# Reordering the end of the first phase of a transformer decoder layer, from its last step to the routed experts

## The chip, the cores and the metric

The kernel runs on one core of one Trainium2 chip. The metric is device microseconds of one execution, the median of three runs. The engines are TensorE (PE in the rows, PEld for its weight loads), VectorE (DVE), ScalarE (ACT), GpSimd (POOL) and SyncE (SP), each with an instruction queue of its own that it works off in order; they wait for one another by semaphores.

## The reference, cut to what matters

One pre-norm decoder layer in float32 on 32 sequences of 64 tokens, 256 wide. Three residual blocks follow one another:

```python
x = x + attn(layernorm(x))            # 16 query heads share one key head and one value head; the value rows serve as queries
x = x + xattn(layernorm(x), ctx, pos) # 32 heads of 8, queries and keys turned by an axial rotary embedding
x = x + ffn(layernorm(x))             # 16 experts of width 176 and a shared expert of width 352

# inside ffn, for each token:
scores = softmax(xt @ gate_w.T)                          # 16 experts in 4 groups
# the two groups with the highest maxima stay, then the four best experts; their scores are scaled to sum 1
out = sum(cw[:, e] * (swiglu(xt @ up[e].T) @ down[e].T) for e in range(16))
out = out + swiglu(xt @ shared_up.T) @ shared_down.T
```

## The kernel before, in words

The 2048 tokens are 16 tiles (T) of 128 rows, two sequences each. The first phase is a software pipeline over tiles, written out step by step: in step n, tile a = n has its self-attention, b = n - 1 its cross-attention's scores, c = n - 2 their weighted sum and projection, d = n - 3 its expert weights, and tile n - 4 its shared expert and its scatter. `loop1` runs 16 such steps; what is still open for tiles 12 to 15 (T - 4 to T - 1) comes behind it in an order written out by hand for each engine (ScalarE L700 to L721, VectorE L1199 to L1286, TensorE L1623 to L1699, GpSimd L480 to L487). An engine has no freedom: what stands behind a waiting instruction in its list waits too.

For a tile these are the pieces that the change moves. Residual of self-attention (`x1`, L1123) and its normalisation (`ln_stats`, `ln_aggregate`, `rsqrt` on ScalarE, `ln_step1` to `ln_step4`, giving xn2). TensorE turns xn2, ScalarE copies it out (`queries_in`), TensorE makes the queries (L1452), VectorE rotates them (`rope`, L1186 to L1194, and `queries_sum`, L1016), TensorE turns them, ScalarE copies (`rotated_queries`), and with the masked keys (`rotated_keys`: rotation on VectorE, sum on GpSimd L477, turn, four copies on ScalarE) come the scores (L1380). VectorE takes their maxima (`maxima`, L1177, two halves), splits them into two bfloat16 parts (`maxima_high`, `maxima_low`), TensorE turns these (`maxima_T`), ScalarE copies them (`less`), TensorE computes the scores a second time, turned (L1356), and subtracts the maxima (L1365), ScalarE exponentiates (`probabilities`), TensorE sums the values with them (`av`, L1341; the values come from `values`, L1473, copied by ScalarE), VectorE turns, divides and turns back (`weighted_sum`), TensorE projects (`cross_project`, L1468), VectorE adds the residual (`cross_out`, giving x2) and normalises again (xn3, kept in `xrow`). TensorE turns xn3, ScalarE copies it out in the loop (`normalised_in`), VectorE for two tiles behind the loop (`gate_in`, L1077). TensorE multiplies by the gate (`gate_of`, L1446), VectorE and ScalarE choose the experts (`gate_shift`, `exp_gate`, `best_groups`, `top_values`, `top_experts`, `weigh_experts`).

The slots of a tile's rows among its experts' rows need a running count over tiles: `places` (TensorE, L1482), `positions`, `slots` (ending in the write of `sloti`, L937) and `count` (VectorE). `scatter` (GpSimd, L458) then sends the tile's rows to the experts' regions in memory in four indirect transfers; `token` writes a token number into a row buffer and waits until the tile three before has been scattered. The shared expert of a tile is `shared_gate` and `shared_lift` (TensorE, 12 matmuls each, L1418), `shared_silu` (ScalarE, L586, which needs another function table than the exponentials: loads L706 to L719), `shared_product` (VectorE, L945), `shared_down` (TensorE, L1440), `shared_sum` (VectorE, L949). Its three buffers are single, so each tile's pieces wait for the tile before.

Behind the last slots VectorE works out which expert each routed tile belongs to (`then`, L1256 to L1278), TensorE turns that table (L1695, L1696) and VectorE copies it out (L1280). SyncE waits for this table and for all scatters and loads the first eight routed tiles (L364 to L371). TensorE waits for the table and for the last shared sum (`xs_done`) and turns the first of them (L1704 to L1711, by L1331). From there the second phase runs 79 routed tiles of 128 rows; GpSimd adds each tile's result to memory (L498).

Accumulator memory has eight banks: four for the scores (SB[0] to SB[3]) and B4 to B7. In the part behind the loop tile 12's shared expert uses B7 and B5, the later ones SB[0] to SB[2].

Of the kernel before, what the change touches and what calls it, by code (L numbers as in the profile page):

```python
# [24 lines left out]
P = 128  # L25
D = 256
# [33 lines left out]
def decoder_kernel(nc, x, ctxT, pos, wk, wv, bk, bv, wo, bo, xwq, xwk, xwv, xwout, xbout, gate, upw, downw,  # L60
                   supw, sdownw, identity, identity_b, head_mask, inject_rows, before, rope_freq, region_base, iota_e,
                   token_ids, pad_rows, tile_ids, ones_f, ones_b, out):
    with ExitStack() as ctx:
# [219 lines left out]
        def gate_bank(t):  # L283

            return B7 if t == INLOOP else SB[0]

        def lift_bank(t):

            return B5 if t == INLOOP else SB[1]

        def down_bank(t):

            return B5 if t <= INLOOP else SB[2]
# [119 lines left out]
        def _(pool):  # L413
# [98 lines left out]
        def _(act):  # L512
# [75 lines left out]
            def values(t):  # L588
# [51 lines left out]
            def step(n, live):  # L640
# [106 lines left out]
        def _(dve):  # L747
# [326 lines left out]
            def gate_in(c):  # L1074

                dve.wait_ge(S["xn3Tp_done"], c + 1)
                dve.tensor_copy(tile_of(xn3T_all, c), B6[:, 0:D]).then_inc(S["xn3T_ev"], 1)  # L1077

            def step(n, live):
# [39 lines left out]
                if live(0):  # L1119
# [54 lines left out]

            def maxima(t, h):
# [23 lines left out]
            gate_shift(T - 3)  # L1199
            slots(T - 4)  # L1200
# [21 lines left out]
            gate_shift(T - 2)  # L1222
# [3 lines left out]
            count(T - 3)  # L1226
            cross_out(T - 1)
# [19 lines left out]
            slots(T - 1)  # L1247
            tn = [0]
# [33 lines left out]
            dve.tensor_copy(tail_i[:], tail_f[:]).then_inc(S["tail_done"], 1)  # L1282
            shared_product(T - 2)
# [40 lines left out]
        def _(pe):  # L1324
# [164 lines left out]
            def step(n, live):  # L1489
# [89 lines left out]
                if live(1):  # L1579
# [5 lines left out]
                    values()  # L1585
# [240 lines left out]
```

## Time and profile before

| | us |
|---|---|
| median of three runs (lowest, highest) | 563.37 (563.13, 565.45) |
| the profiled execution's own time | 564.47 |
| its span, first to last instruction | 562.6 |
| TensorE busy in the span | 489.3 (87%) |
| TensorE weight loads | 378.3 (67%) |
| VectorE busy | 339.0 (60%) |
| ScalarE busy | 269.7 (48%) |
| GpSimd busy | 224.5 (40%) |

Times inside the span are microseconds from its start. Busy shares are means over stages with different limits: the part that the change touches lies between about 278 and 336 us, the routed tiles behind it. A matmul in float32 appears as several instructions, and matmuls are pipelined, so a row of TensorE overlaps the next by a little. In a timeline a bracket behind a row gives the idle time of the engine ahead of it and what ended it.

### The profile page before, as it was taken

To read this page: it belongs to the slowest core of one execution; us is meant where nothing else is said; L and a number is where in the kernel's file an instruction comes from. 1 tells how busy PE (TensorE), PEld (TensorE's weight loads), DVE (VectorE), ACT (ScalarE), POOL (GpSimd) and SP (SyncE) were. 2 spreads that over 40 slices of the span, in tenths; PEclk is the share of its full clock that TensorE was granted. 3 is DMA by queue.
4 is the path that set the end of the run, shared out by engine and by line. 5 is a ranking of instruction groups with operands and counts; after the bars stand their busy time and mean duration, and the time that the engine had idled before them with its cause. 6 is when DMAs were issued, how large, how long until landed. Compare 5 with 4: busy or idle time off the path is not lost.

```text
span 562.6 us, 15285 instructions
## 1 busy us (share of the span) xinstructions
PE 489.3 (87%) x4995; PEld 378.3 (67%) x4996; DVE 339.0 (60%) x1264; ACT 269.7 (48%) x763; POOL 224.5 (40%) x220
## 2 busy tenths in 40 slices
PE   2577799999999999999988669999999999999920
PEld 2355578877878888788767546777777777777710
DVE  3677788888888888888868832333333333333325
ACT  4244656668666687666746203333333344333400
POOL 1111023443223442233330533656666566666630
PEclk9989799999999999999979969999999999999975
DMA  6920123123232232231370134888767666666579
GB/s 215 241 82 12 58 69 105 64 90 109 79 99 70 81 108 94 85 105 54 99 244 5 65 99 78 155 159 148 118 108 114 104 112 105 107 106 108 84 160 326
DMA packets 56779, 62.22 MB, mean 111 GB/s; under 512 B 7664, under 2 KB 51088, under 8 KB 56720
## 3 DMA queue, kind: packets, MB, share of 16 engines
q1 hardware_dynamic: 39984, 39.95, 24.4%
q0 software_dynamic: 14448, 19.31, 20.7%
q10 hardware_dynamic: 2288, 2.18, 1.2%
q8 instruction: 36, 0.59, 0.5%
q14 instruction: 23, 0.19, 0.1%
HBM read 33.18 MB, written 28.23 MB: 109 GB/s over the span
## 4 chain that ended last, share of the span: by engine, by line
PE 76%; DVE 9%; ACT 7%; DMA 4%; issue 2%; SPq 1%; DVEq 0%; POOLq 0%; ACTq 0%
PE scores L1716 17%; PE scores L1725 12%; PE scores L1418 7%; PE bank L1331 6%; PE scores L1356 5%; PE bank L1440 3%; PE bank L1341 3%; PE scores L1380 3%; PE bank L1407 3%; PE scores L1732 3%; PE bank L1452 3%; PE bank L1388 2%; ACT probT L578 2%; PE bank L1468 2%; DVE mS L1177 2%
## 5 line engine op out<-in xcount | busy, mean ns | idle before, releaser
L1716 PE MATMUL scores<-up_s,xn1T 128*128 x316 | 106.6, 460 | 0.7 <-ACT xn1T L726 0.7
L498 POOL DMA_INDIRECT acc<-yspace,xspace x40 | 62.2, 1555 | 58.3 <-DVE yspace L1298 34.3
L1725 PE MATMUL scores<-down_s,xn2T 88*128 x316 | 82.3, 382 | 0.6 <-ACT xn2T L734 0.6
L1293 DVE TENSOR_TENSOR xn<-xn,scores 128x176 f32<-128x176 f32 x79 | 26.7, 337 | 90.7 <-ACT xn L730 90.7
L498 POOL DMA_INDIRECT acc<-yspace,probT x39 | 60.6, 1554 | 31.2 <-DVE yspace L1298 18.9
L1716 PEld LDWEIGHTS scores<-up_s,xn1T 128*128 128x128 f32 x316 | 53.7, 190 | 17.6 <-issue 0.9
L458 POOL DMA_INDIRECT routed<-xrow,sloti x44 | 43.1, 979 | 38.0 <-DVE sloti L937 27.9
L1725 PEld LDWEIGHTS scores<-down_s,xn2T 88*128 88x128 f32 x316 | 53.7, 190 | 6.2 <-issue 0.8
L734 ACT ACTIVATE xn2T<-scores 88x256 f32<-88x256 f32 x79 | 30.0, 380 | 56.8 <-PE scores L1732 56.8
L730 ACT ACTIVATE xn<-scores 128x176 f32<-128x176 f32 x79 | 25.1, 317 | 64.6 <-PE scores L1716 64.6
L477 POOL TENSOR_TENSOR kr<-kr,ks 128x256 f32<-128x256 f32 x16 | 11.6, 727 | 100.3 <-DVE ks L1194 100.3
L1418 PE MATMUL scores<-xn3T_all,sup_s 128*128 128x128 f32 x360 | 45.9, 281 | 0.0
L1418 PEld LDWEIGHTS scores<-xn3T_all,sup_s 128*128 128x128 f32 x360 | 45.0, 197 | 0.8
L1177 DVE TENSOR_REDUCE mS<-scores 128x16 f32<-128x1024 f32 x32 | 38.7, 1219 | 10.0 <-PE scores L1380 10.0
L526 ACT ACTIVATE lnv<-mv 128x1 f32<-128x1 f32 x32 | 6.5, 203 | 70.2 <-DVE mv L751 68.9
L1356 PEld LDWEIGHTS scores<-qT,kblk 32*128 32x128 f32 x1024 | 30.1, 187 | 7.5 <-DVE mS L1177 7.5
L726 ACT ACTIVATE xn1T<-bank 128x256 f32<-128x256 f32 x79 | 30.4, 384 | 8.1 <-PE bank L1331 7.8
L1298 DVE TENSOR_SCALAR yspace<-scores,xspace 128x256 f32<-128x256 f32 x40 | 19.3, 484 | 24.2 <-PE scores L1725 24.2
L1356 PE MATMUL scores<-qT,kblk 32*128 32x64 f32 x1024 | 32.3, 273 | 1.9 <-DVE mS L1177 1.7
L1298 DVE TENSOR_SCALAR yspace<-scores,probT 128x256 f32<-128x256 f32 x39 | 18.9, 484 | 23.1 <-PE scores L1725 23.1
L578 ACT ACTIVATE probT<-scores 128x1024 f32<-128x1024 f32 x32 | 31.3, 1045 | 1.1 <-PE scores L1365 1.1
L458 POOL DMA_INDIRECT routed<-prob,sloti x20 | 19.8, 989 | 29.4 <-DVE sloti L937 24.8
(235 smaller groups left out, 1020.3 us busy)
## 6 DMA issues: line engine op xcount, KB each, us to landing
up_s<-in_upw SPq DMA_DIRECT2D x16, 352.0 KB
xspace<-routed SPq DMA_DIRECT2D x40, 136.5 KB, 2.4
probT<-routed SPq DMA_DIRECT2D x39, 136.5 KB, 2.6
acc<-zeros SPq DMA_DIRECT2D x34, 128.0 KB, 3.1
down_s<-in_downw SPq DMA_DIRECT2D x16, 176.0 KB
routed<-pad SPq DMA_DIRECT2D x17, 136.5 KB, 3.1
xn3T_all<-acc SPq DMA_DIRECT2D x4, 512.0 KB, 6.4
out<-xres SPq DMA_DIRECT2D x4, 512.0 KB, 4.2
```

Source lines behind the costliest of these rows:

```text
L458: pool.indirect_dma_start(routed, bass.IndirectOffsetOnAxis(ap=sloti[t % 3][:, k:k + 1], axis=0), xrow[t % 3], None).then_inc(S[f"scattere ...
L498: pool.indirect_dma_start(acc[k % 2], bass.IndirectOffsetOnAxis(ap=xg[k][:, D:D + 1].bitcast(I32), axis=0), y[k], None, compute_op=ALU.add ...
L578: act.activation(probT_flat[:, 1024 * h:1024 * h + 1024], scores[:, 1024 * h:1024 * h + 1024], ACT.Exp, scale=XSCALE).then_inc(S["prob_don ...
L726: act.activation(xgT[:], B4[:, 0:D], ACT.Copy).then_inc(S["xgT_ev"], 1)
L734: act.activation(aT.rearrange("p c q -> p (c q)"), SB[2][0:HALF_I, 0:2 * P], ACT.Copy).then_inc(S["aT_ev"], 1)
L1177: dve.reduce_max(mS[:, 2 * h:2 * h + 2, :], scores[:, 1024 * h:1024 * h + 1024] .rearrange("p (r h k) -> p r h k", r=2, k=SEQ), AX.X).then ...
L1298: dve.tensor_scalar(y[k], SB[1 + 2 * (k % 2)][:, 0:D], xg[k][:, bass.ds(e + (D + 1), 1)], None, ALU.mult).then_inc(S["y_done"], 1)
L1331: last = pe.transpose(bank[:, h * P:h * P + P], src[:, h * P:h * P + P], ident[:])
L1356: last = pe.matmul(SB[r_][:, o:o + SEQ], kblk[g, f, s_, 2 * j:2 * j + 2, :].rearrange("p h k -> p (h k)"), qT[g, f, q], start=f == 0 and j ...
L1418: last = pe.matmul(bank[:, j * P:j * P + P], sup_s[:, h, v, j * P:j * P + P], xn3T_all[:, t, h * P:h * P + P], start=h == 0, stop=h == 1)
L1716: last = pe.matmul(SB[0][:, 0:2 * INTER], xgT[:, h * P:h * P + P], up_s[:, bass.ds(e, 1), h, :].rearrange("p a n -> p (a n)"), start=h == ...
L1725: last = pe.matmul(SB[1 + 2 * (k % 2)][:, 0:D], aT[:, h, :], down_s[:, bass.ds(e, 1), h, :].rearrange("p a n -> p (a n)"), start=h == 0, s ...
```

## The change

The second half of step 15 and everything behind the loop is written in another order on TensorE, VectorE, ScalarE and GpSimd. In that half step VectorE writes xn2 of tile 15 ahead of tile 13's normalisation, the rotation of the keys and tile 12's expert weights (`last_half`); TensorE leaves the turn of tile 13's rows and tile 12's places to the part behind the loop; ScalarE does the values and the maxima earlier and leaves the exponentials and the rows to later. Behind the loop tile 15's queries come first, the shared expert of tile 12 comes behind all attention, and that of tile 13 is split around the last slots: its product and its way down stand behind them, with the lift of tile 14 and the gate of tile 15, ahead of the table's two matmuls on TensorE. Tile 12's positions, slots, count and scatter come later than before. The gates' logits of tiles 13 to 15 and the rows of tile 13 go to B5, the values of tile 15 to B4, and tile 12's shared expert to SB[0] to SB[2]. ScalarE copies all turned rows out (`gate_in` is gone), and one pair of table loads is gone. In the diff, indents are cut, and of TensorE's waits only the new ones stand.

```diff
 def gate_bank(t):
-    return B7 if t == INLOOP else SB[0]
+    return SB[0]
 def lift_bank(t):
-    return B5 if t == INLOOP else SB[1]
+    return SB[1]
+def weights_bank(t):
+    return B6 if t < T - 3 else B5
+def values_bank(t):
+    return B5 if t < T - 1 else B4
+def rows_bank(t):
+    return B5 if t == T - 3 else B6
 def down_bank(t):
-    return B5 if t <= INLOOP else SB[2]
+    return B5 if t < INLOOP else SB[2]
...
 loop1(pool, step)
-scatter(T - 4)
 next_xbout(T - 1)
 token(T - 3)
 token(T - 2)
+scatter(T - 4)
+scatter(T - 3)
 token(T - 1)
-scatter(T - 3)
 scatter(T - 2)
 scatter(T - 1)
...
-    act.activation(tile_of(xn3T_all, t), B6[:, 0:D], ACT.Copy).then_inc(S["xn3T_ev"], 1)
+    act.activation(tile_of(xn3T_all, t), rows_bank(t)[:, 0:D], ACT.Copy).then_inc(S["xn3T_ev"], 1)
...
+    if not more(n):
+        rsqrt(1, a)
+        values(b)
+        less(b)
+        rsqrt(2, c)
+        return
...
 loop1(act, step)
+queries_in(T - 1)
+probabilities(T - 2, 0)
 probabilities(T - 2, 1)
 rotated_keys(T - 1)
-queries_in(T - 1)
+rotated_queries(T - 1)
+normalised_in(T - 3)
+values(T - 1)
 exp_gate(T - 3)
-rotated_queries(T - 1)
-values(T - 1)
+rsqrt(2, T - 2)
+less(T - 1)
+probabilities(T - 1, 0)
+probabilities(T - 1, 1)
+normalised_in(T - 2)
 act.preload_act_table_set("silu_and_others")
 shared_silu(T - 4)
 act.preload_act_table_set("natural_log_exp_and_others")
-less(T - 1)
-rsqrt(2, T - 2)
-probabilities(T - 1, 0)
-probabilities(T - 1, 1)
 exp_gate(T - 2)
+rsqrt(2, T - 1)
+normalised_in(T - 1)
+exp_gate(T - 1)
 act.preload_act_table_set("silu_and_others")
 shared_silu(T - 3)
-act.preload_act_table_set("natural_log_exp_and_others")
-rsqrt(2, T - 1)
-exp_gate(T - 1)
-act.preload_act_table_set("silu_and_others")
 shared_silu(T - 2)
 shared_silu(T - 1)
...
-def gate_in(c):
-    dve.wait_ge(S["xn3Tp_done"], c + 1)
-    dve.tensor_copy(tile_of(xn3T_all, c), B6[:, 0:D]).then_inc(S["xn3T_ev"], 1)
...
+    if not more(n):
+        last_half(a, b, c, d)
+        return
...
+def last_half(a, b, c, d):
+    dve.wait_ge(S["x1_done"], a + 1)
+    ln_stats(1, a)
+    ln_aggregate(1, a)
+    maxima(b, 0)
+    shared_sum(early(a))
+    maxima(b, 1)
+    cross_out(c)
+    maxima_high(b)
+    maxima_low(b)
+    ln_step1(1, a)
+    ln_step2(1, a)
+    ln_step3(1, a)
+    ln_step4(1, a, xn2, "xn2_done")
+    dve.wait_ge(S["x2_done"], c + 1)
+    ln_stats(2, c)
+    ln_aggregate(2, c)
+    dve.wait_ge(S["kp_done"], a + 1)
+    for part in rope(B7, kr, ks, a, "ks_done"):
+        part()
+    top_values(d)
+    top_experts(d)
+    weigh_experts(d, c)
...
 loop1(dve, step)
-gate_shift(T - 3)
-slots(T - 4)
 dve.wait_ge(S["q_done"], T)
 for part in rope(B6, qr, qs, T - 1, "qs_done"):
     part()
...
 maxima(T - 1, 1)
 maxima_high(T - 1)
 maxima_low(T - 1)
-shared_product(T - 4)
+gate_shift(T - 3)
+positions(T - 4)
 cross_out(T - 2)
+slots(T - 4)
+count(T - 4)
 dve.wait_ge(S["x2_done"], T - 1)
 ln_stats(2, T - 2)
 ln_aggregate(2, T - 2)
-count(T - 4)
 best_groups(T - 3, 2, T - 2)
-gate_in(T - 2)
 top_values(T - 3)
 top_experts(T - 3)
-shared_sum(T - 4)
 weigh_experts(T - 3)
-gate_shift(T - 2)
 weighted_sum(T - 1)
 positions(T - 3)
 slots(T - 3)
 count(T - 3)
+gate_shift(T - 2)
 cross_out(T - 1)
 dve.wait_ge(S["x2_done"], T)
 ln_stats(2, T - 1)
 ln_aggregate(2, T - 1)
-shared_product(T - 3)
+shared_product(T - 4)
 best_groups(T - 2, 2, T - 1)
-gate_in(T - 1)
 top_values(T - 2)
 top_experts(T - 2)
 weigh_experts(T - 2)
 gate_shift(T - 1)
-shared_sum(T - 3)
 positions(T - 2)
 slots(T - 2)
 count(T - 2)
+shared_sum(T - 4)
 best_groups(T - 1)
 top_values(T - 1)
 top_experts(T - 1)
 weigh_experts(T - 1)
 positions(T - 1)
 slots(T - 1)
+shared_product(T - 3)
...
 dve.tensor_copy(tabT[:].rearrange("a b t -> a (b t)"), B5[0:1, 0:2 * P]).then_inc(S["tab_done"], 1)
 then(dve.tensor_tensor(tail_f[:], cnt[0:1, :], base_e[0:1, :], op=ALU.add))
 dve.tensor_copy(tail_i[:], tail_f[:]).then_inc(S["tail_done"], 1)
+shared_sum(T - 3)
 shared_product(T - 2)
 shared_sum(T - 2)
 shared_product(T - 1)
...
+    if not more(n):
+        return
...
 L = T - 1
+pe.wait_ge(S["xn2_done"], T)
+pe.wait_ge(S["mT_ev"], L)
+transpose2(B6, xn2).then_inc(S["xn2Tp_done"], 1)
+pe.wait_ge(S["xn2T_ev"], T)
+queries()
+pe.wait_ge(S["ks_done"], T)
+rotated_keys(L)
+pe.wait_ge(S["vblk_ev"], 4 * L)
+pe.wait_ge(S["o2T_ev"], L - 1)
+pe.wait_ge(S["prob_done"], 2 * L - 1)
+av(0)
+pe.wait_ge(S["prob_done"], 2 * L)
+av(1).then_inc(S["av_done"], 1)
+pe.wait_ge(S["xn3_done"], L - 1)
+transpose2(rows_bank(L - 2), xrow[(L - 2) % 3]).then_inc(S["xn3Tp_done"], 1)
+rotated_queries(L)
+pe.wait_ge(S["qT_ev"], T)
+pe.wait_ge(S["kblk_done"], 4 * T)
+scores_of().then_inc(S["s_done"], 1)
 gate_of(L - 2)
-av(0)
-values()
-rotated_keys(L)
-transpose2(B6, xn2).then_inc(S["xn2Tp_done"], 1)
-av(1).then_inc(S["av_done"], 1)
-queries()
-shared_gate(L - 3)
-rotated_queries(L)
-scores_of().then_inc(S["s_done"], 1)
-shared_lift(L - 3)
+pe.wait_ge(S["sel_done"], L - 2)
+pe.wait_ge(S["macc_done"], L - 3)
+places(L - 3)
 cross_project()
+pe.wait_ge(S["ctxV_in"], 16 * T)
+values(L)
 turned_scores_of().then_inc(S["turned_done"], 1)
 maxima_T()
-shared_down(L - 3)
 for half in range(2):
     less_maxima(half).then_inc(S["inj_done"], 1)
-transpose2(B6, xrow[(T - 2) % 3]).then_inc(S["xn3Tp_done"], 1)
+pe.wait_ge(S["vblk_ev"], 4 * T)
 av(0)
 av(1).then_inc(S["av_done"], 1)
+pe.wait_ge(S["xn3_done"], L)
+transpose2(rows_bank(L - 1), xrow[(L - 1) % 3]).then_inc(S["xn3Tp_done"], 1)
+shared_gate(L - 3)
+pe.wait_ge(S["sel_done"], L - 1)
+pe.wait_ge(S["macc_done"], L - 2)
+pe.wait_ge(S["slotE_done"], L - 2)
+places(L - 2)
+pe.wait_ge(S["lsh_done"], L - 1)
 gate_of(L - 1)
+pe.wait_ge(S["o2T_ev"], T)
+cross_project()
+shared_lift(L - 3)
 shared_gate(L - 2)
-places(L - 2)
-shared_lift(L - 2)
-cross_project()
-shared_down(L - 2)
-transpose2(B6, xrow[(T - 1) % 3]).then_inc(S["xn3Tp_done"], 1)
+transpose2(rows_bank(L), xrow[L % 3]).then_inc(S["xn3Tp_done"], 1)
+shared_down(L - 3)
+pe.wait_ge(S["lsh_done"], L)
+pe.wait_ge(S["xn3T_ev"], T)
+gate_of(L)
 places(L - 1)
-gate_of(L)
+shared_lift(L - 2)
 shared_gate(L - 1)
-shared_lift(L - 1)
 places(L)
+pe.wait_ge(S["saT_done"], L - 2)
+shared_down(L - 2)
+shared_lift(L - 1)
 shared_gate(L)
 pe.matmul(B5[0:1, 0:P], tcols[:, 0:1], ident[:], start=True, stop=True)
```

## Rows read from the trace of the kernel before

**Rows 1.** Busy time by stretch: us, PE, PEld, DVE, ACT, POOL, granted clock, DMA share, GB/s.
```profile
277.90:297.60 19.70, 16.48 (x247) 12.54 (x232) 13.11 (x48) 8.44 (x26) 6.24 (x11) 0.83 0.57 182
297.60:322.70 25.10, 18.62 (x252) 15.91 (x252) 21.50 (x108) 11.19 (x19) 6.78 (x7) 0.99 0.10 35
322.70:336.30 13.60, 8.76 (x36) 6.59 (x34) 5.55 (x31) 0.49 (x1) 4.92 (x6) 0.64 0.30 96
```

**Rows 2.** Chain of waits ahead of the first routed tile: start, us, what.
```profile
322.54 0.20 DVE sloti L937
...
328.44 2.93 PE scores L1440 x6
331.36 1.95 PE scores L1418 x12
...
334.00 1.58 PE scores L1440 x6
...
336.28 0.43 PE bank L1331 x2
```

**Rows 3.** Timeline, last scatter and first load: start, us, engine, line, tile.
```profile
328.18 0.97 POOL L458 DMA_INDIRECT routed<-xrow,sloti  x1 [0.30 <-issue]
...
331.79 0.36 SPq L371 DMA_DIRECT2D xspace<-routed  x1
```

**Rows 4.** The page's DMA issues: count, KB each, median us to landing.
```profile
xspace<-routed SPq DMA_DIRECT2D x40, 136.5 KB, 2.4
```

**Rows 5.** Timeline of VectorE around step 15's second half.
```profile
280.28 1.21 DVE L1177 TENSOR_REDUCE mS<-scores 128x16 f32<-128x1024 f32 x1
...
286.31 0.79 DVE L777 TENSOR_SCALAR xn<-xres,mv,rstd 128x256 f32<-128x256 f32 x1
...
288.57 0.17 DVE L937 CAST sloti<-slotf 128x4 int32<-128x4 f32 x1
...
294.38 1.01 DVE L1016 TENSOR_TENSOR qs<-qr,qs 128x256 f32<-128x256 f32 x1
...
297.59 2.35 DVE L1177 TENSOR_REDUCE mS<-scores 128x16 f32<-128x1024 f32 x2 [0.24 <-PE scores L1380]
```

**Rows 6.** VectorE's groups, 297.6 to 336: busy us, mean ns; idle before, releaser.
```profile
L945 DVE TENSOR_TENSOR prob<-prob,scores 128x384 f32<-128x384 f32 x3 | 1.7, 554 | 1.6 <-PE scores L1418 1.6
...
L1077 DVE COPY xn3T_all<-bank 128x256 f32<-128x256 f32 x2 | 0.8, 424 | 0.2
L1050 DVE TENSOR_TENSOR xres<-bank,xbout 128x256 f32<-128x256 f32 x2 | 0.8, 421 | 0.5 <-PE bank L1468 0.5
L777 DVE TENSOR_SCALAR xrow<-xres,mv,rstd 128x256 f32<-128x256 f32 x2 | 0.8, 413 | 0.0
...
L762 DVE TENSOR_SCALAR nt<-mv,rs 128x1 f32<-128x1 f32 x2 | 0.4, 212 | 0.8 <-ACT rs L528 0.8
...
L954 DVE TENSOR_REDUCE lmx<-bank 128x1 f32<-128x16 f32 x2 | 0.3, 175 | 0.4 <-PE bank L1446 0.3
```

**Rows 7.** Timeline of ScalarE and TensorE, 283 to 320.
```profile
283.41 1.14 ACT L597 ACTIVATE vblk<-bank 64x128 f32<-64x128 f32 x4
...
284.91 0.64 PE L1365 MATMUL scores<-mT,inj 32*128 32x128 bf16 x16 [1.18 <-ACT mT L604]
...
292.20 1.13 PE L1452 MATMUL bank<-xwq_s,xn2T 128*128 128x256 f32 x4 [0.52 <-ACT xn2T L609]
...
316.68 2.92 PE L1418 MATMUL scores<-xn3T_all,sup_s 128*128 128x128 f32 x24
```

**Rows 8.** Busy time by stretch, columns of rows 1; the clock is the third last.
```profile
285.00:291.00 6.00, 5.73 (x78) 4.24 (x82) 3.02 (x12) 2.91 (x5) 1.87 (x3) 0.50 0.98 292
...
323.00:332.00 9.00, 5.58 (x19) 4.07 (x19) 4.31 (x26) 0.49 (x1) 4.86 (x5) 0.50 0.26 95
```

**Rows 9.** Timeline of ScalarE, tile 14's table load and silu.
```profile
317.67 1.28 ACT L719 ACT_TABLE_LOAD   x1
318.96 0.49 ACT L586 ACTIVATE prob<-scores 128x384 f32<-128x384 f32 x1
```

More of the change, by code:

```diff
@@ L597, in values @@
                         act.activation(vblk[64 * hp:64 * hp + 64, s_, :, 8 * hp:8 * hp + 8],
-                                       B5[64 * s_:64 * s_ + 64, 0:D].rearrange("p (c h d) -> p c h d", h=2, d=HD)[:, :, hp, :],
+                                       values_bank(t)[64 * s_:64 * s_ + 64, 0:D].rearrange("p (c h d) -> p c h d", h=2, d=HD)[:, :, hp, :],
                                        ACT.Copy).then_inc(S["vblk_ev"], 1)
@@ L953, in gate_shift @@
                 dve.wait_ge(S["gate_done"], d + 1)
-                dve.reduce_max(lmx[:], B6[:, 0:E], AX.X).then_inc(S["lmx_done"], 1)
+                dve.reduce_max(lmx[:], weights_bank(d)[:, 0:E], AX.X).then_inc(S["lmx_done"], 1)
                 dve.wait_ge(S["lmx_done"], d + 1)
-                dve.tensor_scalar(lsh[:], B6[:, 0:E], lmx[:], None, ALU.subtract).then_inc(S["lsh_done"], 1)
+                dve.tensor_scalar(lsh[:], weights_bank(d)[:, 0:E], lmx[:], None, ALU.subtract).then_inc(S["lsh_done"], 1)
             def slots(d):
@@ L1445, in gate_of @@
                 for h in range(C2):
-                    last = pe.matmul(B6[:, 0:E], xn3T_all[:, t, h * P:h * P + P], gate_s[:, h, :], start=h == 0, stop=h == 1)
+                    last = pe.matmul(weights_bank(t)[:, 0:E], xn3T_all[:, t, h * P:h * P + P], gate_s[:, h, :], start=h == 0, stop=h == 1)
                 last.then_inc(S["gate_done"], 1)
@@ L1469, in cross_project, with values @@
                 last.then_inc(S["wout_done"], 1)
-            def values():
-                pe.matmul(B5[:, 0:D], ctxV[:], xwv_s[:], start=True, stop=True).then_inc(S["v_done"], 1)
+            def values(t):
+                pe.matmul(values_bank(t)[:, 0:D], ctxV[:], xwv_s[:], start=True, stop=True).then_inc(S["v_done"], 1)
             def maxima_T():
@@ L1584, in step @@
                         pe.wait_ge(S["av_done"], c + 1)
-                    values()
+                    values(b)
                 if live(0):
@@ L1623, in _ @@
             L = T - 1
+            pe.wait_ge(S["xn2_done"], T)
[17 more added lines that the diff above has]
+            scores_of().then_inc(S["s_done"], 1)
             pe.wait_ge(S["xn3T_ev"], L - 1)
             gate_of(L - 2)
-            pe.wait_ge(S["prob_done"], 2 * L - 1)
-            pe.wait_ge(S["vblk_ev"], 4 * L)
-            pe.wait_ge(S["o2T_ev"], L - 1)
-            av(0)
-            pe.wait_ge(S["ctxV_in"], 16 * T)
-            pe.wait_ge(S["xs_done"], L - 3)
-            values()
-            pe.wait_ge(S["slotE_done"], L - 2)
-            rotated_keys(L)
-            pe.wait_ge(S["xn2_done"], T)
-            pe.wait_ge(S["lsh_done"], L - 1)
-            transpose2(B6, xn2).then_inc(S["xn2Tp_done"], 1)
-            pe.wait_ge(S["prob_done"], 2 * L)
-            av(1).then_inc(S["av_done"], 1)
-            pe.wait_ge(S["xn2T_ev"], T)
-            queries()
-            pe.wait_ge(S["kblk_done"], 4 * T)
-            shared_gate(L - 3)
-            rotated_queries(L)
-            pe.wait_ge(S["qT_ev"], T)
-            scores_of().then_inc(S["s_done"], 1)
-            pe.wait_ge(S["vblk_ev"], 4 * T)
-            shared_lift(L - 3)
+            pe.wait_ge(S["sel_done"], L - 2)
+            pe.wait_ge(S["macc_done"], L - 3)
+            places(L - 3)
             pe.wait_ge(S["o2T_ev"], L)
             cross_project()
+            pe.wait_ge(S["ctxV_in"], 16 * T)
+            values(L)
             pe.wait_ge(S["max_done"], 2 * T)
@@ L1659, in _ @@
                 less_maxima(half).then_inc(S["inj_done"], 1)
-            pe.wait_ge(S["xn3_done"], L)
-            transpose2(B6, xrow[(T - 2) % 3]).then_inc(S["xn3Tp_done"], 1)
+            pe.wait_ge(S["vblk_ev"], 4 * T)
             pe.wait_ge(S["prob_done"], 2 * T - 1)
@@ L1684, in _ @@
             places(L - 1)
-            pe.wait_ge(S["xn3T_ev"], T)
-            gate_of(L)
+            shared_lift(L - 2)
             shared_gate(L - 1)
-            shared_lift(L - 1)
             pe.wait_ge(S["sel_done"], T)
```

5 lines of the change are left out of this document (removed).

## The prediction

> **What bounds the kernel now.** I cut the trace first into the stretches between the last step's attention and the first routed tile [rows 1]. From 277.9 to 297.6 us no engine is full: TensorE is busy 16.5 of 19.7 us, VectorE 13.1, and TensorE's granted clock averages 0.83, so a chain of waits runs through all engines there. From 297.6 to 322.7 VectorE is busy 21.5 of 25.1 us; that stretch is VectorE's. From 322.7 to 336.3 nobody is full (VectorE 5.6, TensorE 8.8 of 13.6, at clock 0.64). Behind 336.3 TensorE is busy 200 of 226 us on the routed tiles.
>
> Then I followed the chain of waits through the last stretch [rows 2]. The last slots (sloti, L937) end at 322.74; VectorE then works out the routing table, and the shared product of tile 14 comes behind it. From 328.44 the shared expert takes down 2.93 us, lift 1.95, down 1.58, and the sum; only at 336.28 does TensorE turn the first routed tile. That tile's rows come over another path: the last scatter is issued at 328.18, the load of the first rows at 331.79 [rows 3], and such a load lands 2.4 us after its issue in the median [rows 4], so they are there near 334.5. The shared expert, not the scatter, ends last, by some 1.8 us. All that starts the routed tiles earlier moves the end by as much, since the change leaves their loop as it is.
>
> **The change, part by part.** Up to the first residual of tile 15 (277.86) the order is the same, and so are all steps before.
>
> *First stretch: the second half of step 15.* Before, VectorE ends the maxima at 281.49 and writes xn2 of tile 15 only from 286.31 to 287.10 [rows 5], with tile 13's normalisation, tile 12's expert weights and the keys' rotation ahead of it. After, only the cross-attention sum (0.42), two maxima parts and three small normalisation steps (some 0.2 each) stand between, then the write at its undisturbed 0.41 [rows 6]: 281.5 + 0.4 + 5 x 0.2 + 0.4 = 283.3. ScalarE gives the turned maxima out right when TensorE has them, since the four copies of values (1.14 us from 283.41 [rows 7]) now go ahead of that wait: 284.05 instead of 284.86. TensorE then does maxima 0.42, turn 0.44, ScalarE copies 0.40, queries 1.13 (queries from their row, maxima and turn as at full clock; at the lower one the maxima took 0.64 [rows 7]): 286.5. Before, the queries ended at 293.33, because the gate, the values, both weighted sums and the keys of other tiles stood first, at half clock. VectorE is not ready at 286.5: statistics of tile 13 (0.6), keys (1.0) and tile 12's weights (2.0) run from 283.3 to 286.9, and I add 0.4 because its writes stall beside GpSimd's additions: xn2 took 0.79 there instead of 0.41, the queries' sum 1.01 where 0.43 is usual [rows 5]. Both additions only move (keys to about 285, the residual's to 285.7), so the stall is not gone. Then rotation and sum 1.4, turn 0.44, copy 0.38, scores 1.12: 290.8. ScalarE has the keys' copies done by then (exponentials to 287.3, copies 1.57 to 288.9). The maxima of tile 15 start at 290.8 instead of 297.59 [rows 5]: 6.8 us.
>
> *Second stretch: from these maxima to the last slots, 25.15 us on VectorE.* Out go two copies of turned rows, 2 x 0.42 = 0.84 (ScalarE does them, which is idle over half of this stretch: 11.2 busy of 25.1), and the product and sum of tile 13, 0.55 + 0.42 = 0.97 (the sum priced as the cross-attention sum of the same shape), which move behind the slots. Waits shrink: 0.84 for ScalarE's root becomes about 0.45, because expert steps of tile 13 no longer run out before it; 0.53 for tile 15's projection goes under a gate shift; 0.34 for the gate goes under copies by ScalarE [rows 6]: 1.2. In come tile 12's positions and slots (0.16 + 0.67) and tile 13's gate shift (0.44), which lay earlier and ended with the slots at 288.74 [rows 5]. 25.15 - 0.84 - 0.97 - 1.2 + 0.83 + 0.44 = 23.4. Last slots: 290.8 + 23.4 = 314.2, 8.5 earlier. The covers are thin. With TensorE at full clock I find the last weighted sum 0.3 us ahead of VectorE, the projection 0.4, tile 12's lift level with it, and the gate of tile 14 (which stands before the last places) 0.3 ahead. Bounds of the stretch: 22.2 if all waits were free, 25.9 if each of the four slips by 0.6.
>
> *The scatters.* Tile 12's slots move from 288.74 to about 294.7, so its four issues start at about 295.9 instead of 289.55; they end by 301, and their landing releases tile 15's row write only near 305.5. The last eight issues take 1.27 us each, 0.97 and a pause of 0.30 [rows 3]. Slots of tile 14 come 4.9 us before the last ones (call the last ones S), so the issues run from S - 4.1 to S + 6.1, the landing is 2.6 later as now (329.15 to 331.79), the first load 2.8: S + 11.5.
>
> *Third stretch: from the last slots to the first routed tile, 13.54 us now.* After: product of tile 13 (0.6), then TensorE has down of 13, lift of 14 and gate of 15 in front of the table's two matmuls: 1.56 + 1.45 + 1.45 (24 shared matmuls took 2.92 [rows 7]). VectorE's table (3.4 us) is hidden below that. Table matmuls 0.7, copy and tail 0.7, sum of 13 0.35, product of 14 0.6, down 1.6, lift 1.45, product 0.6, down 1.6, sum 0.43, issue 0.25: 13.3, if TensorE keeps the full clock. Sum: 314.2 + 13.3 = 327.5 against 336.28, 8.8 us, and the rows are there at S + 11.5, 1.8 earlier.
>
> *The clock.* It is the unknown. In rows it fell to 0.50 after a wait of 1.18 us behind a busy stretch (284.9 to 291.5), and to 0.50 again at 322.4, after ten microseconds with waits of 1.7 to 1.9 us, until 332.3 [rows 7, 8]. 0.50 is the 1.2 GHz level. After, the first of these waits is some 0.3 us, but I count waits of about 1 us near 295 and 297 and 2 us just before S. Prices from rows at either level: in the first stretch queries, weighted sums and scores double, +2.7 (to +3.7); in the second +1.3 to +3.0, as lift and projection come late; in the third the three new units +4.3, the table's matmuls +0.35, together +4.6, and +4.2 more if it stays down to the end (down was 2.93 at the low level, 1.58 at the full one [rows 2]). None at all is the other end. I take one spell of 2.3, between the cheapest and the dearest of the three, as the old kernel has two spells in this part.
>
> *ScalarE's tables.* One pair of loads goes; ScalarE waits there anyway: nothing gained. The remaining load before tile 13's silu costs 1.28 and the silu starts 0.01 later [rows 9]; so gate of 14 may begin 1.8 after tile 15's exponentials and ends 0.3 before the last selection. The Trainium skill, ScalarE: Activation LUTs, section What ACT_TABLE_LOAD costs, puts a switch at about 2.66 us, as a drain of about 1.38 follows the load. By that, the silu would come 1.4 later, the gate of 14 would hold the last places by some 1.1, and the gain would be 5.4 instead of 6.5. The trace does not agree: no gap follows a load here.
>
> Gain 8.8 - 2.3 = 6.5. Against the profiled execution's own 564.47 (span 562.6 and 1.87 around it) that is 557.97; the median of three runs is 1.10 lower, 563.37, so 556.9.
>
> **Rivals.**
> 1. *The tail eats most of it.* The clock falls before S and the three shared units that now stand ahead of the table run at half level: gain 8.8 - 4.6 - 0.6 = 3.6, 559.8. For it: the same level there now, and a 2 us wait before S. Against: more shared work of TensorE lies in the ten microseconds before than now.
> 2. *Waits trade places.* With four thin covers, VectorE waits at each; together with the first spell the second stretch stays at 25.9 and the gain falls below 2.8: about 562. Against: VectorE loses 1.8 us of work in it, whatever TensorE does.
> 3. *Slower.* One mechanism, the low clock, at one place: from the wait for tile 12's last attention on it stays down until the first routed tile. Price: second stretch +3.0, gate of 14 in front of the last places +1.4, third +8.8: 13.2 against 8.8, so 4.4 slower, 567.8. It decides once the low level costs over 8.8, that is, if it lasts beyond the table's matmuls. Against: it came back after 6.6 and 9.9 us before, and the work here is denser.
> 4. *The rows' arrival takes over.* The scatters of tile 12 now start 6 us later; if the last eight issues slip by over 1.8 the first load ends last. With a second pause of 0.30 at each of the eight they come 2.4 later: 0.6 beyond, 557.5.
> 5. *A load holds ScalarE for twice its row*: gate of 14 late by 1.1, 558.0. No row shows such a gap.
> That the change does not do what it says I find no place for: each moved call has its wait met by the times above.
>
> **Numbers.** Forecast 0.54, rival 1 0.24, rival 2 0.10, rival 3 0.05, rival 4 0.05, rival 5 0.02. Likeliest 556.9; its own range 554.3 (no spell, no stall) to 559. For 8 in 10 the range takes in rival 1 and some of rival 2: 554.0 to 561.0. A measurement of this kernel tells 0.5%, 2.8 us, from no change. Faster by more: 0.54 + 0.19 + 0.07 = 0.80; within: rival 2 and the slower part of rival 1, 0.15; slower 0.05.
>
> **What would show it.** Right: the maxima of tile 15 (L1177's last pair) starting near 291, the last sloti near 314 to 316, VectorE without copies of rows, the first turn of a routed tile near 328 to 330, just behind the last shared sum, with the first rows landed before. Wrong in the first stretch: queries of tile 15 ending after 288. Wrong in the second: waits of VectorE over 0.5 us for L1418, L1468 or L1446. Wrong in the third: over 15 us from the last sloti to that turn, with granted clock 0.50 in it. The prediction as a whole fails if the routed part, 226.3 us from its first turn to the end, changes by more than 1 us, for I move it without touching it.

## The result and the profile after

The changed kernel takes 557.86 us, the median of four runs (551.16 to 558.34), against 564.41 (563.13 to 567.45) for the kernel before beside it: ratio 0.9874, 95% interval 0.9831 to 0.9917. The forecast of 556.9 (554.0 to 561.0) is 1.0 below it. A second set gave 557.61 (555.10 to 558.85, seven runs) against 563.11: 0.9903 (0.9870 to 0.9936). The profiled execution took 558.34, its span is 556.4, its mean granted clock 0.965 (before 564.47, 562.6, 0.953). The 551.16 came at a mean clock of 0.976; it was not profiled, and why it lies 2.7 below the fastest execution of e3 and e9, at the same clock, stays open.

Cut at the start of tile 15's first residual (x1), at its maxima (L1177, now L1220), at the end of the last slots and at the first routed turn, each profiled execution falls into these lengths in us (the runs a0 to e10 are described under Experiments). In brackets stands the time at the low clock level, 2 x (1 - granted clock) summed over slices of at most 1 us; one such stretch of time is called a spell below. Only the profile of e8 fell in a slow execution (564.85 us, where that kernel's fastest took 554.96), so only its first stretch, at full clock, is compared:

| kernel | ahead of x1 | x1 to maxima | maxima to last slots | slots to first turn | routed part |
|---|---|---|---|---|---|
| before | 277.42 | 20.17 (6.8) | 25.15 (0.5) | 13.54 (9.7) | 226.32 |
| after | 276.46 | 13.59 (0) | 25.32 (6.8) | 14.43 (3.4) | 226.60 |
| a0, after again | 276.42 | 13.58 (0) | 24.23 (3.4) | 12.79 (0) | 226.68 |
| e1 | 276.70 | 18.01 (6.8) | 25.06 (6.8) | 12.79 (0) | 226.14 |
| e3 | 275.87 | 13.59 (0) | 23.33 (0) | 12.79 (0) | 226.52 |
| e4 | 280.50 | 18.91 (3.4) | 25.15 (0) | 11.53 (0) | 226.61 |
| e5 | 277.20 | 13.54 (0) | 24.46 (0) | 12.79 (0) | 226.51 |
| e6 | 276.40 | 13.59 (0) | 23.90 (0) | 11.63 (0) | 226.58 |
| e7 | 277.15 | 18.91 (3.4) | 24.98 (0) | 13.78 (6.8) | 226.38 |
| e8 | 280.93 | 15.48 (0) | 25.07 (6.8) | 14.46 (3.4) | 227.06 |
| e9 | 276.23 | 13.58 (0) | 23.32 (0) | 12.80 (0) | 227.27 |
| e10 | 275.83 | 13.51 (0) | 23.90 (0) | 12.36 (0) | 227.40 |

The span lost 6.2 us: 0.96 ahead of x1, where the order is the same, 6.58 in the first stretch; 0.17, 0.89 and 0.28 were given back in the others. The 0.96 is within chance: ahead of x1 the lengths run from 275.83 (e10) to 280.50 (e4), over the same instructions. And 20.17 is not the only length of the old order: e7, whose first stretch is that of the kernel before, shows 18.91, with 3.4 us at the low level instead of 6.8. Busy time by stretch, after, which answers [rows 1] in its first three lines and [rows 8] in the others (columns of rows 1):

```profile
276.50:290.05 13.55, 11.59 (x237) 8.59 (x230) 12.69 (x43) 7.37 (x19) 2.35 (x6) 1.00 0.57 177
290.05:315.37 25.32, 19.48 (x247) 17.51 (x247) 20.99 (x110) 10.64 (x24) 10.94 (x12) 0.87 0.23 83
315.37:329.80 14.43, 10.85 (x58) 9.18 (x59) 6.53 (x32) 0.98 (x2) 4.80 (x5) 0.88 0.32 100
...
285.00:291.00 6.00, 4.88 (x114) 3.49 (x113) 5.62 (x19) 3.31 (x8) 0.41 (x3) 1.00 0.99 331
296.00:303.00 7.00, 5.82 (x92) 5.53 (x84) 5.11 (x25) 4.16 (x6) 3.03 (x4) 0.51 0.21 80
316.00:320.00 4.00, 4.00 (x16) 3.58 (x17) 3.09 (x22) 0.45 (x1) 3.09 (x4) 0.58 0.33 119
323.00:332.00 9.00, 5.96 (x30) 4.59 (x31) 2.27 (x6) 0.88 (x2) 0.00 (x0) 1.00 0.37 99
```

The first stretch is now VectorE's, 12.69 of 13.55 us, at full clock throughout; before, 285 to 291 was at 0.50. Two other spells came, 296 to 303 in the second stretch and 316 to 320 in the third; from 323 on the clock is 1.00.

VectorE's timeline after, answering [rows 5] and, in the bracket of L992, [rows 6]:

```profile
279.33 1.21 DVE L1220 TENSOR_REDUCE mS<-scores 128x16 f32<-128x1024 f32 x1
...
281.85 0.41 DVE L797 TENSOR_SCALAR xn<-xres,mv,rstd 128x256 f32<-128x256 f32 x1
...
284.07 0.43 DVE L921 CAST eidf<-eidx 128x4 f32<-128x4 uint32 x1
...
284.54 0.65 DVE L925 SCALAR_TENSOR_TENSOR wsum<-lsum,wsum 128x1 f32<-128x1 f32 x1
...
286.42 0.42 DVE L1229 TENSOR_TENSOR qr<-bank,cosq 128x256 f32<-128x256 f32 x1
...
302.47 0.17 DVE L992 TENSOR_TENSOR slotE<-bank,base_e 128x16 f32<-128x16 f32 x1 [1.16 <-PE bank L1527]
```

The row of L1229 is the rotation of tile 15's queries, without a wait. Before, VectorE waited 4.62 us for these queries (VectorE's timeline, before):

```profile
293.37 0.43 DVE L1186 TENSOR_TENSOR qr<-bank,cosq 128x256 f32<-128x256 f32 x1 [4.62 <-PE bank L1452]
```

TensorE's timeline after, answering [rows 7]:

```profile
283.15 0.42 PE L1409 MATMUL scores<-mT,inj 32*128 32x128 bf16 x16 [0.37 <-ACT mT L616]
...
284.42 1.13 PE L1496 MATMUL bank<-xwq_s,xn2T 128*128 128x256 f32 x4 [0.47 <-ACT xn2T L621]
...
295.67 0.43 PE L1409 MATMUL scores<-mT,inj 32*128 32x128 bf16 x16 [1.03 <-ACT mT L616]
297.27 1.93 PE L1385 MATMUL bank<-probT,vblk 128*32 128x64 f32 x64 [1.18 <-ACT probT L590]
...
299.62 2.77 PE L1462 MATMUL scores<-xn3T_all,sup_s 128*128 128x128 f32 x12
302.18 0.22 PE L1526 MATMUL bank<-sel,tri 128*128 128x16 bf16 x1
```

xn2 of tile 15 is written 0.41 us long at 281.85 and its queries end at 285.55. In the second stretch TensorE waits 1.03 and 1.18 us, the clock falls near 296, between the two waits, the 12 matmuls of tile 12's gate take 2.77 us, and the places of tile 13, queued behind them, make VectorE wait 1.16.

The chain of waits after, answering [rows 2]:

```profile
315.96 2.26 PE scores L1484 x6
318.22 3.60 PE scores L1462 x24
...
323.92 1.56 PE scores L1484 x6
325.48 1.35 PE scores L1462 x12
...
327.52 1.58 PE scores L1484 x6
...
329.80 0.42 PE bank L1375 x2
```

The first line is tile 13's way down, the second the lift of tile 14 and the gate of tile 15, with the low level over most of the time from 316 to 320; the rest ran at full clock. The last scatter was issued at 320.57 and the first load at 324.10, which with the 2.4 us of [rows 4] lands near 326.5, over 3 us before the turn that uses it.

### The profile page after: what moved, and what is told of

It reads as the page before. It is cut to its first block, busy times and chain, and to the rows that moved or that the text cites. A ratio compares the mean times of both kernels' runs of the same rounds, so it can differ in the third digit from the quotient of the medians.

```text
span 556.4 us, 15282 instructions
## 1 busy us (share of the span) xinstructions
PE 485.7 (87%) x4995; PEld 377.1 (68%) x4996; DVE 338.5 (61%) x1262; ACT 268.2 (48%) x763; POOL 225.5 (41%) x220
## 4 chain that ended last, share of the span: by engine, by line
PE 75%; DVE 10%; ACT 6%; DMA 4%; issue 2%; SPq 1%; ACTq 0%; DVEq 0%; POOLq 0%
PE scores L1768 17%; PE scores L1777 12%; PE scores L1462 7%; PE bank L1375 6%; PE scores L1400 4%; PE bank L1385 3%; PE bank L1484 3%; PE scores L1784 3%; PE scores L1424 3%; PE bank L1496 3%; PE bank L1451 3%; PE bank L1432 3%; ACT probT L590 2%; PE bank L1512 2%; DMA prob<-in_wo 2%
## 5 line engine op out<-in xcount | busy, mean ns | idle before, releaser
L1462 PE MATMUL scores<-xn3T_all,sup_s 128*128 128x128 f32 x384 | 49.5, 283 | 1.3 <-ACT prob L598 1.3
L1462 PEld LDWEIGHTS scores<-xn3T_all,sup_s 128*128 128x128 f32 x384 | 48.8, 200 | 2.4 <-issue 1.5
L1220 DVE TENSOR_REDUCE mS<-scores 128x16 f32<-128x1024 f32 x32 | 38.7, 1220 | 7.9 <-PE scores L1424 7.9
L1784 PE MATMUL scores<-ident,xn 128*88 128x128 f32 x158 | 30.4, 273 | 0.6 <-DVE xn L1337 0.6
```

The lines of the kernel that those rows point to most:

```text
L1220: dve.reduce_max(mS[:, 2 * h:2 * h + 2, :], scores[:, 1024 * h:1024 * h + 1024] .rearrange("p (r h k) -> p r h k", r=2, k=SEQ), AX.X).then ...
L1462: last = pe.matmul(bank[:, j * P:j * P + P], sup_s[:, h, v, j * P:j * P + P], xn3T_all[:, t, h * P:h * P + P], start=h == 0, stop=h == 1)
L1784: last = pe.transpose(SB[2][0:HALF_I, h * P:h * P + P], act_[:, h * HALF_I:h * HALF_I + HALF_I], ident[:])
```

## Experiments

**a0: the changed kernel again**, to see which of its stretches repeat.

> The changed kernel once more, for its spread. Order theory (the gain lies in the order of the first stretch, 6.6 us from x1 of tile 15 to the maxima of tile 15, and holds in every execution): the stretch from the start of x1 to the start of these maxima is 13.6 us again within 0.3, and the median near 558. Clock theory (the gain is a matter of how many spells of low granted clock an execution happens to have, as the one run of 551.2 at mean clock 0.976 beside three of 558 at 0.963 suggests): executions spread between 551 and 558, and those near 551 have a mean clock of 0.975 or more.

The first stretch repeated to 0.01 us, as the order theory had it, and the routed part to 0.08; the other two fell by 1.09 and 1.64. Busy time by stretch, the second and third stretch:

```profile
289.99:314.23 24.24, 18.43 (x247) 16.49 (x247) 21.01 (x110) 10.63 (x24) 10.98 (x12) 0.93 0.24 84
314.23:327.02 12.79, 9.20 (x58) 7.79 (x59) 6.53 (x32) 0.98 (x2) 4.80 (x5) 1.00 0.30 97
```

VectorE's and ScalarE's busy time is that of the first profile to 0.04 us; the clock is 0.93 and 1.00 where it was 0.87 and 0.88. So the same kernel runs with a long spell and a second one, or with a short one and none, and the tail's spell costs 14.43 - 12.79 = 1.64. None of the seven executions came near 551.

**e3 and e9: TensorE kept busy in its waits.** The changed kernel with matmuls of 128 x 128, whose results nobody reads, where TensorE waits.

```diff
+def fill(count):
+    for _ in range(count):
+        pe.matmul(B4[:, 0:P], ident[:], xwout_s[:, 0, 0:P], start=True, stop=True)
...
 maxima_T()
+pe.wait_ge(S["vblk_ev"], 4 * T)
+fill(4)
 for half in range(2):
     less_maxima(half).then_inc(S["inj_done"], 1)
-pe.wait_ge(S["vblk_ev"], 4 * T)
+fill(4)
...
 shared_lift(L - 2)
+fill(4)
 shared_gate(L - 1)
 places(L)
+fill(5)
...
+fill(5)
 shared_down(L - 1)
```

> The changed kernel with small matmuls of no use on TensorE in its five longest waits (4, 4, 4, 5 and 5 of 128x128 by 128, about 0.25 us each, into a free bank). If the low clock costs what the prediction priced (second stretch about 1.9, third 1.1), the granted clock stays at 1.00 in both stretches, the last slots come 23.4 us behind the maxima of tile 15 instead of 25.3, the first routed turn 13.3 behind the slots instead of 14.4: 3 us gained, about 555. Rival: the waits themselves and not the clock set these stretches; then nothing is gained, and the matmuls of no use delay what follows them, 558 to 559.

> The filled kernel again, beside the one with the early product on the same chip, since their medians (554.2 and 557.0) stood against their stages (from x1 to the first routed turn 49.7 and 49.1 us). If the medians differ because executions have more or fewer spells of low clock ahead of x1 of tile 15, where both are the same code, this one spreads from 553.5 to 558 as the other did, and its median is 554 to 557. Rival: the filled kernel is steadier for a reason of its own, and all executions lie within 553.5 to 556.

554.23 us (553.88 to 555.57, six runs), 0.9861 (0.9829 to 0.9894) of the kernel before; as e9, on another chip, 554.23 again (554.12 to 555.07), 0.9855 (0.9814 to 0.9897), all within the narrow range that the rival of e9 named. That is 3.4 under the changed kernel measured beside e3 (557.61), and the lowest median here. Its stretches:

```profile
289.46:312.80 23.34, 21.09 (x280) 18.88 (x281) 20.80 (x110) 10.64 (x24) 10.96 (x12) 1.00 0.26 93
312.80:325.60 12.80, 10.81 (x72) 9.09 (x70) 6.54 (x32) 0.98 (x2) 4.81 (x5) 1.00 0.30 98
```

and TensorE's timeline at the two waits:

```profile
293.88 1.11 PE L1672 MATMUL bank<-xwout_s,ident 128*128 128x128 f32 x8
295.06 0.43 PE L1409 MATMUL scores<-mT,inj 32*128 32x128 bf16 x16
295.42 1.16 PE L1672 MATMUL bank<-xwout_s,ident 128*128 128x128 f32 x8
296.58 0.65 PE L1385 MATMUL bank<-probT,vblk 128*32 128x64 f32 x32
297.49 0.65 PE L1385 MATMUL bank<-probT,vblk 128*32 128x64 f32 x32 [0.26 <-ACT probT L590]
298.35 1.50 PE L1462 MATMUL scores<-xn3T_all,sup_s 128*128 128x128 f32 x12
```

The gate that took 2.77 takes 1.50, and VectorE's 1.16 us wait is gone. TensorE does more and the part ends earlier, so the rival, that the waits and not the clock set these stretches, falls. None of the five profiles of the changed kernel with all or nearly all of these fillers (e3, e5, e6, e9, e10) has low-level time between x1 and the first turn; both profiles of it without fillers have some. Which of the five places matter was not separated. Against 23.33, a spell in the second stretch costs 0.90 (a0, 3.4 us long) or 1.99 (after, 6.8 us long).

**e4: the same medicine for the old order**, as rival to the reordering: is it the clock alone?

```diff
 maxima_T()
+if not more(n):
+    fill(4)
...
+fill(6)
 shared_down(L - 2)
...
+fill(6)
 pe.wait_ge(S["sel_done"], L)
...
 shared_lift(L - 1)
+fill(6)
...
 shared_gate(L)
+fill(7)
...
+fill(4)
 shared_down(L - 1)
```

> The kernel before with matmuls of no use in its long waits (4 in step 15, then 6, 6, 6, 7 and 4). Clock theory: the change's gain is the clock's, so this kernel comes to 558 as well. Order theory: it gains only what its two spells cost, 2 to 4 us, so 560 to 562, and the first stretch, 20.2 us from x1 to the maxima of tile 15, loses at most 2.7 of that and stays over 17, against 13.6 in the changed kernel.

560.65 us (556.86 to 565.52, twelve runs), 0.9952 (0.9921 to 0.9983). This lies in the 560 to 562 of the order theory; the 558 of the clock theory did not come. The first stretch is 18.91 with a spell of 3.4 us, as in e7, which has no fillers, so here they did not keep the clock up, and the old order's length at full clock was not measured. An estimate from 20.17 with 6.8 us at the low level and 18.91 with 3.4 is 17.65 with none, 4.1 above the 13.59 of the new order. The second stretch stays at 25.15. The third falls from 13.54 to 11.53, and there TensorE's timeline has a new releaser:

```profile
336.09 0.41 PE L1331 MATMUL bank<-ident,xspace 128*128 128x128 f32 x2 [1.08 <-DMA xspace<-routed]
```

The rows' arrival, not the shared expert, now ends last: rival 4's mechanism, in the old kernel, as soon as its shared expert runs at full clock. The second and third stretch ran at full clock in e4 and in e3, so there the two orders compare: the new one gains 1.82 in the second (25.15 to 23.33) and gives 1.26 back in the third (11.53 to 12.79). Most of the order's gain lies in the first stretch.

**e1 and e8: the old half step on VectorE.** The call of `last_half` is taken out, and with it tile 12's `positions` in this step, which come behind the loop; ScalarE takes tile 13's root first again. e8 adds four fillers behind `maxima_T` in this step and six behind the loop's end.

```diff
+        rsqrt(2, c)
         rsqrt(1, a)
         values(b)
         less(b)
-        rsqrt(2, c)
         return
...
-    if not more(n):
-        last_half(a, b, c, d)
-        return
...
-    if live(3):
+    if live(3) and more(n):
         positions(d)
```

> VectorE's second half of step 15 in the old order (last_half undone, with the two roots on ScalarE), all else as changed. Order theory, split: xn2 comes 3.9 later, but VectorE is then free for the queries' rotation at once, so the maxima of tile 15 start 15.8 us behind the start of x1 instead of 13.6: 2.2 us lost, about 560; the other 4.4 of the 6.6 belong to the order on TensorE and ScalarE. Rival: the whole first stretch hangs on the early xn2; then 3.9 us or more are lost, 562. Clock theory: no difference beyond the spread of the spells.

> The kernel with VectorE's old half step (maxima of tile 15 18.0 us behind the start of x1, with granted clock 0.50 from 286.4 to 293), now with matmuls of no use in its two waits of 1.2 and 1.8 us ahead of the turn of xn2 (4 and 6). If the miss of 2.2 there was the low clock that these waits bring, the stretch comes to 15.8 and the clock stays at 1.00 in it; the median falls from 560.7 to about 558.5. Rival: the old order itself costs the 4.4; the stretch stays at 18.0.

e1: 560.68 us (559.70 to 562.55, ten runs), 0.9972 (0.9945 to 0.9999). The first stretch is 18.01 against 13.59: 4.4 us, twice the 2.2 of the order theory and in the range of its rival, 3.9 or more. TensorE's timeline, e1:

```profile
284.19 0.43 PE L1406 MATMUL scores<-mT,inj 32*128 32x128 bf16 x16 [1.17 <-ACT mT L616]
286.44 0.69 PE L1372 MATMUL bank<-ident,xn 128*128 128x128 f32 x2 [1.82 <-DVE xn L797]
287.60 2.07 PE L1493 MATMUL bank<-xwq_s,xn2T 128*128 128x256 f32 x4 [0.47 <-ACT xn2T L621]
```

and e8:

```profile
288.42 0.43 PE L1406 MATMUL scores<-mT,inj 32*128 32x128 bf16 x16 [0.23 <-ACT mT L616]
290.69 0.44 PE L1372 MATMUL bank<-ident,xn 128*128 128x128 f32 x2 [0.30 <-DVE xn L797]
291.60 1.13 PE L1493 MATMUL bank<-xwq_s,xn2T 128*128 128x256 f32 x4 [0.47 <-ACT xn2T L621]
```

With the waits filled the queries take 1.13 instead of 2.07 and the stretch is 15.48, where 15.8 was expected. So VectorE's order is worth 15.48 - 13.59 = 1.9 by itself, and 2.5 more as it removes the waits behind which the clock fell. Of the 6.58 gained, the remaining 20.17 - 18.01 = 2.2 is what TensorE's and ScalarE's order bring while VectorE keeps the old one; both these profiles have 6.8 us at the low level. Together the order is worth some 4.1 of the 6.58 and the spell 2.5, which agrees with the estimate under e4. e8 took 559.13 (554.96 to 564.85, ten runs), 0.9915 (0.9880 to 0.9950).

**e5 and e7: the two copies.** e5 is e3 with the copies of tiles 14 and 15 on VectorE; e7 the kernel before with them on ScalarE.

```diff
 # e5, VectorE
 weighted_sum(T - 1)
+gate_in(T - 2)
...
 best_groups(T - 2, 2, T - 1)
+gate_in(T - 1)
...
 # e7, ScalarE; VectorE's two gate_in calls go
+normalised_in(T - 2)
 exp_gate(T - 2)
...
+normalised_in(T - 1)
 exp_gate(T - 1)
```

> The filled kernel with the turned rows of tiles 14 and 15 copied by VectorE again (tile 14's behind the last weighted sum, tile 15's behind the choice of groups), to price the copies without spells of low clock. The order theory's price: VectorE has hardly a wait between the maxima of tile 15 and the last slots in the filled kernel, so both copies show: 23.3 becomes 24.1 us, and the median 554.2 becomes 555.0. Rival: the copies lie beside waits and cost nothing, 23.3 and 554.2.

> The kernel before with ScalarE copying the turned rows of tiles 14 and 15, nothing else changed. Order theory: the stretch from the maxima of tile 15 to the last slots, 25.15 us, loses two copies and two short waits and comes to 24.1 to 24.3; the median is about 0.9 below the kernel before, 562.2. Rival: TensorE or ScalarE bounds that stretch at the copies, and it stays at 25.1.

e5: 556.75 us (554.60 to 557.27, four runs), 0.9871 (0.9834 to 0.9909); the second stretch grew by 1.13, more than the two copies' 0.84, as VectorE also waits 0.51 for tile 15's projection, which e3 does not. The median lies 2.5 above e3's, where 0.8 was expected; in the profiles, 1.33 of their 2.35 lies ahead of x1, in instructions that did not change. VectorE's timeline, e5:

```profile
303.70 0.42 DVE L1068 TENSOR_TENSOR xres<-bank,xbout 128x256 f32<-128x256 f32 x1 [0.51 <-PE bank L1517]
```

e7: 563.40 (561.71 to 566.57, ten runs), 1.0009 (0.9977 to 1.0041): no change in the median, and in the second stretch 0.17 where I expected about 0.9. VectorE's timeline, e7, shows where the rest went:

```profile
305.60 0.17 DVE L956 TENSOR_REDUCE lmx<-bank 128x1 f32<-128x16 f32 x1 [0.41 <-PE bank L1446]
...
314.04 0.36 DVE L919 CAST sel<-self 128x16 bf16<-128x16 f32 x1
...
315.16 0.17 DVE L956 TENSOR_REDUCE lmx<-bank 128x1 f32<-128x16 f32 x1 [0.39 <-PE bank L1446]
```

The gate of tile 14 is now waited for 0.41 us, that of tile 15 0.39 instead of 0.34, and the second selection slid beside the scatters: its cast takes 0.36 against 0.17 before, and over the three selections L919, L920 and L909 grew by 0.34 in all. 0.84 - 0.46 - 0.34 leaves 0.04, near the 0.17 found. In the new order VectorE waits for no gate in this stretch (e3). So the copies' gain hangs on the order around them.

**e6 and e10: the product of tile 13 ahead of the last selection** (in e3, with fills 4, 4, 4, 0, 4).

```diff
 best_groups(T - 1)
+shared_product(T - 3)
...
 slots(T - 1)
-shared_product(T - 3)
```

> The filled kernel with the product of tile 13 ahead of the last choice of experts instead of behind the last slots. The slots come 0.55 later, but TensorE starts on the way down of tile 13 at once behind the last places, so the table's matmuls no longer wait for three units: the first routed turn comes 11.9 us behind the slots instead of 12.8, and its first rows land some 0.6 to 1.1 us ahead of it, so the way of the rows is nearly the bound. 0.4 us faster than the filled kernel, about 553.8. Rival: the rows' arrival takes over (as in the filled kernel before, where the turn waited for the load) and the gain is gone: 554.2 to 554.6.

> The filled kernel with the early product of tile 13 again. By the stages it is 0.6 us faster than the filled kernel: median 0 to 1 below that of the run beside it. Rival: the place without matmuls of no use (behind the last places) lets the clock fall in some executions, and it is 1 to 3 us slower, with low clock between the last slots and the first routed turn in its trace.

The stretches moved as meant in e6, 0.57 longer and 1.16 shorter, but its median is 557.02 (553.88 to 558.32, six runs), and 555.54 (553.43 to 560.38) on the chip on which e9 took 554.23: not faster, against both expectations. e10's rival, low clock in the third stretch, does not show in its profile either. The chain of waits, e10:

```profile
317.90 4.33 DMA routed<-xrow,sloti
...
323.29 2.17 DMA xspace<-routed
...
325.60 0.43 PE bank L1375 x2
```

The last scatter takes 4.33 us to land and the first load follows 5.39 us behind its issue (323.29 - 317.90), against 3.66 in e6 and 3.52 in e9, so here TensorE waits for the rows and the third stretch is 12.36, not 11.63. In e6 the last shared sum still ended last, so this order is bound by the rows only when a scatter lands late. Of e10's six runs the two above 558 have a mean clock of 0.965 and 0.964, the four below 0.974 to 0.976; but in e6 the slowest, 558.32, has 0.973. What spreads these two kernels stays open.

## Why the prediction came out as it did

*First stretch, 6.8 forecast, 6.58 measured.* From the end of x1 the queries were to end 8.64 us on and ended 8.65 on (285.55 - 276.90), and VectorE, not they, was late: the rotation starts at 286.42, 9.51 behind the end of x1, where the forecast has 287.3, 9.4 behind it. The mechanism was the one named. (The terms from there add up to 290.6, not to the 290.8 written.) But 6.8 was taken against one execution of the old order; against the 18.91 of e7 the gain is 5.3, so the close agreement is partly luck. The stall beside GpSimd's additions, put at 0.4, cost some 0.8: it fell on a cast of 4 elements (0.43 us, elsewhere 0.17) and on a scalar step (0.65, elsewhere 0.15), no longer on xn2. Each ends with the addition beside it (284.50 and 285.19, where GpSimd's end at 284.47 and 285.17). The Trainium skill (SBUF — State Buffer, section Who interferes with whom) has it that operations with two inputs in that memory contend with GpSimd instructions that read it, and that casts can; the two rows are one of each, so the trace agrees.

*Second stretch, 23.4 forecast at full clock.* e3 shows 23.33. The sum holds: the copies and the wait for tile 15's projection stand in it with 0.84 + 0.53, and e5, where both come back, is 1.13 longer. Its condition did not hold: in the profile the stretch is 25.32, and a VectorE wait over 0.5 us came, though not for one of the three lines named: 1.16 us for tile 13's places, queued behind tile 12's gate at the low level. The whole gain of the stretch was gone in this execution: one cover gave way, as in rival 2, by the clock, as in rival 3.

*Third stretch, 13.3 forecast at full clock, 12.79 measured* (a0, e1, e3, e5). The forecast was too long by 0.5; with a spell of 3.4 us it is 14.43. The rows were forecast to be there 11.5 after the last slots; 324.10 + 2.4 - 315.37 gives 11.1, well ahead of the turn.

*The clock* is the term that was mis-sized: one spell for 2.3 was taken. The profile holds two, for 1.99 and 1.64, together 3.6; a0 holds one, for 0.90. Over the stretches behind x1 the kernel gained 58.86 - 53.34 = 5.5 in its first profile and 58.86 - 50.60 = 8.3 in a0; 6.5 lies between. At full clock (e3) the gain is 58.86 - 49.71 = 9.15, where the prediction has 8.8. In the first profile the spells took 3.6 of it instead of 2.3, and 0.96 ahead of x1 made up for most of that, so it is partly luck that the median came out within 1.0 of 556.9. That a fall can follow waits of about 1 us was read rightly from [rows 7, 8], and e3 and e8 show it by taking the waits away. The Trainium skill (TensorE: Matmul & The Clock Gate, section Part 1: The HAM clock gate) says that the throttled state is the default, which activity releases; the fillers agree, 0.87 and 0.88 becoming 1.00.

*The table load.* Rival 5 fell. ScalarE's timeline after, answering [rows 9]:

```profile
310.44 1.28 ACT L738 ACT_TABLE_LOAD   x1
311.74 0.49 ACT L598 ACTIVATE prob<-scores 128x384 f32<-128x384 f32 x1
```

The silu starts 0.02 us behind the load, where the Trainium skill (ScalarE: Activation LUTs, section What ACT_TABLE_LOAD costs) has a drain of about 1.38; the measurement decides.

*Rivals 1 to 4.* Rival 2's 562 does not come out of its own terms: 25.9 instead of 23.4 and a first spell of 2.7 to 3.7 leave 2.6 to 3.6 of the 8.8, which is 559.8 to 560.8. Of the waits named for the second stretch two came, both under 0.5: 0.40 for tile 15's projection and 0.29 for tile 12's lift. The tail did run partly at the low level, at 1.64 instead of 4.6 us, since the clock came back at 320. It never stayed down to the first turn. The rows' arrival was not the bound in the changed kernel; it is in e10 and, in the old order, in e4, so it stands close behind. The routed part moved by 0.28 us in the profile and by up to 1.1 on e9's and e10's chip, without a change in it.

## What to carry to other kernels

Cut the trace at the same events before and after, and read each length beside its granted clock: a gain of 1 or 2 us in a stretch can vanish into a spell at half clock, which differs from one execution of a kernel to the next. Compare two orders where both ran at the same clock. When an order is changed on several engines, list TensorE's waits of about 1 us in the new one as well; filling them with matmuls that nobody reads brought 3.4 us here and a narrower spread. And an edit's price holds in its order only: copies that cost 1.13 in the new order were worth 0.17 in the old.

## What was not expected of the hardware

The same wait is followed by the low level in one execution and not in the next: waits of 1.35 and 1.53 us around the last slots are followed by 0.58 from 316 to 320 in the first profile, waits of 1.34 and 1.53 in a0 by 1.00. Nor are low spells dear as such: of some 35 to 55 us at the low level in an execution of the kernel before, about 21 lie behind 540.7 us in its profile, where TensorE runs no instruction any more, and over 46 executions of it on two chips the span grows by 0.30 us for each us at the low level (correlation 0.82). A scatter's landing varied too: between the last issue and the first load lie 5.39 us in e10 and 3.52 (e9) to 3.86 (e3) in the others, enough to change which path ends last.
